# A unit's queries turned a second time with their maxima in two columns, and a planner that times loads

## What was changed

`collect` writes the two parts of a unit's maxima into columns 33 and 34 of the natural queries `q_nat`. "turn m" then turns the unit's queries again, in four transposes of 128x128 where one of 128x16 stood, and ScalarE copies the whole turned block of 128x512 over the unit's stacked queries, once the unit's last plain-score product is through. VectorE's copy of the turned maxima and the four transfers of each unit are gone; GpSimd clears the two columns before a new pair of queries is written. The planner gives stack and context loads times of arrival, holds plain scores, scores and projections back by them, and issues context loads behind a stack load or in a unit's first six tiles. The factors and the weight of layer 0's output are loaded ahead of the list, into room of their own; layer 1's value weight, x and the row biases are loaded at unit 3. The square root of the normalisation stands after the centring.

```diff
+        self.rows_at, self.stack_at, self.arrival = {}, {0: 0.0, 1: 0.0}, 0.0
+        self.todo, self.writes, self.ctx_loads = [], [], []
         self.stacked, self.next_stack = 1, None
         self.prologue()
         self.main()
...
-                self.slow += [("variance", b), ("root", b)]
-                self.slow += [("centre", b, r) for r in range(self.QT)] + [("inverse", b)]
+                self.slow += [("variance", b)] + [("centre", b, r) for r in range(self.QT)]
+                self.slow += [("root", b), ("time",), ("time",), ("inverse", b)]
                 self.slow += [("normalise", b, r) for r in range(self.QT)]
...
-                    self.ctx_now[c], self.ctx_since[c] = z + 1, self.now
-                    self.step("load ctx", z + 1, c)
+                    self.ctx_now[c], self.ctx_since[c] = z + 1, None
+                    self.ctx_loads.append((z + 1, c))
...
+        self.enter("half", half, max(self.ring_free[bank], self.stack_at[unit]))
...
+    LOAD_CTX, LOAD_STACK = 5500, 9000
     DRAIN, LOAD, HOP, SEEN = 70, 107, 100, 205
     SCORE, MAX, VALUE = 213, 168, 427
     EXP, REDUCE, AFTER = 493, 483, 90
-    TURN = {"turn q": 436, "turn m": 110, "turn o": 218, "turn att": 218, "turn x": 436, "turn mask": 436}
+    TURN = {"turn q": 436, "turn m": 436, "turn o": 218, "turn att": 218, "turn x": 436, "turn mask": 436}
...
+        if kind == "turn m":
+            self.rows_at[name[1]] = max(self.scalar_free, end + self.SEEN) + 700
         if kind == "turn m" and self.next_stack == name[1] + 2:
             self.load_stack()
-        if kind in ("turn att", "turn x"):
+        if kind in ("turn att", "turn x", "turn m"):
             self.scalar_free = max(self.scalar_free, end + self.HOP) + 600
             self.ring_free[bank] = self.scalar_free + self.HOP
...
-        self.step("load w", "wo")
-        self.step("load lora", "o")
...
-        self.step("load layer 1")
+        self.step("load wk1")
...
-            todo.append(((2 * pair - 2) * NT, (2 * pair - 3) * NT, ("q", pair)))
+            todo.append(((2 * pair - 2) * NT, (2 * pair - 3) * NT + 1, ("q", pair)))
...
-            return all(self.ctx_now[c] == z and (z == 0 or self.ctx_since[c] + 2 <= self.now) for c in chunks)
+            return all(self.ctx_now[c] == z and self.ctx_since[c] is not None and
+                       (not now or self.ctx_since[c] <= max(self.free)) for c in chunks)
...
-                assert self.ready(entry), (name, self.now)
-                self.todo.remove(entry)
-                self.todo.insert(0, entry)
-            self.background()
+                self.load_ctx()
+                assert self.ready(entry, False), (name, self.now)
+                self.background(entry)
+            else:
+                self.background()
...
+        if u == 3:
+            self.step("load layer 1")
...
-        self.step("stack", self.next_stack)
-        self.stacked, self.next_stack = self.next_stack, None
+        u = self.next_stack
+        self.step("stack", u)
+        if u >= self.L0 or u % 2 == 0:
+            self.arrival = max(self.arrival, max(self.free) + 2000) + self.LOAD_STACK
+        self.stack_at[u] = self.arrival
+        self.stacked, self.next_stack = u, None
+        self.load_ctx()
+    def load_ctx(self):
+        for z, c in self.ctx_loads:
+            self.step("load ctx", z, c)
+            self.arrival = max(self.arrival, max(self.free) + 2000) + self.LOAD_CTX
+            self.ctx_since[c] = self.arrival
+        self.ctx_loads = []
...
-        self.enter("half", half, self.score_free[n % 2])
+        self.enter("half", half, max(self.score_free[n % 2], self.rows_at[u]))
...
+        if self.next_stack is None and s % self.NT < 6:
+            self.load_ctx()
...
-            score_wait = max(0.0, self.score_free[(2 * s + half) % 2] - self.begins("half", half)) if score else None
+            score_wait = max(0.0, max(self.score_free[(2 * s + half) % 2], self.rows_at[u]) -
+                             self.begins("half", half)) if score else None
...
-                max(0.0, self.ring_free[self.ring_turn % len(self.ring_owner)] - self.begins("half", row))
+                max(0.0, max(self.ring_free[self.ring_turn % len(self.ring_owner)],
+                             self.stack_at[self.max_at[row] // (CHUNKS // 2)]) - self.begins("half", row))
...
-    NORM = {"sums": 950, "variance": 200, "root": 0, "centre": 620, "inverse": 200, "normalise": 620}
+    NORM = {"sums": 950, "variance": 200, "root": 0, "time": 0, "centre": 620, "inverse": 200, "normalise": 620}
...
-        m_nat = sb("m_nat", [P, 2, 2, 2, ROWS // 2], F32R)
...
-        few_rows = sb("few_rows", [32 + 2 * ROWS, T], F32R)
-        neg_row = few_rows[0:B, :]
-        m_turned = few_rows[32:32 + 2 * ROWS, 0:2 * P].rearrange("r (u n) -> r u n", u=2)
+        neg_row = sb("neg_row", [B, T], F32R)
         chunk_max = sb("chunk_max", [P, 2, 2, ROWS // 2, NM])
         neg_max = sb("neg_max", [P, 2, 2, ROWS // 2])
         recip = sb("recip", [P, 2, QT, GH])
         stats = sb("stats", [P, QT, 6])
         moments = sb("moments", [P, QT, 2])
         rstd = sb("rstd", [P, QT])
-        lora_a = att_t[0:RANK, :, :].rearrange("p k s -> p (k s)")
-        lora_b = att[0:RANK, :, :].rearrange("p q h -> p (q h)")
+        lora_a = [att_t[0:RANK, 2 * i:2 * i + 2, :].rearrange("p k s -> p (k s)") for i in range(2)]
+        lora_b = [att[0:RANK, i, :] for i in range(2)]
+        lora_a.append(xt_sb[0:RANK, 1, 0:2, :].rearrange("p k s -> p (k s)"))
+        lora_b.append(xt_sb[0:RANK, 1, 2:4, :].rearrange("p k s -> p (k s)"))
...
+        s_no_max = sem("s_no_max")
...
                     e.wait_ge(s_const, Q_NAT)
+                    if u >= 4:
+                        e.wait_ge(s_no_max, u // 2 - 1)
...
                     e.wait_ge(s_m_nat, u + 1)
-                    engine.transpose(ring[bank_of["turn m", u]][0:2 * ROWS, 0:P],
-                                     m_nat[:, u % 2, :, :, :].rearrange("p a b r -> p (a b r)").bitcast(F32),
-                                     ident[:, :]).then_inc(s_made["turn m"], 1)
+                    for j in range(2):
+                        for q in range(QT):
+                            n, at = q * 8 + GH * (u % 2) + 2 * j, (j * QT + q) * P
+                            done = engine.transpose(
+                                ring[bank_of["turn m", u]][:, at:at + P],
+                                q_nat[:, u // 2 % 2, n:n + 2, :].rearrange("p n r -> p (n r)").bitcast(F32),
+                                ident[:, :])
+                    done.then_inc(s_made["turn m"], 1)
...
-                    e.wait_ge(s_m[u % 3], 64 * (u // 3 + 1))
+                    e.wait_ge(s_taken["turn m"], u + 1)
...
+                elif kind == "read turn m":
+                    u, = a
+                    e.wait_ge(s_made["turn m"], u + 1)
+                    e.wait_ge(s_made["max"], max(made["max", u, half, CHUNKS // 2 - 1] for half in range(2)))
+                    engine.activation(q_stack[:, u % 3, :, :].rearrange("d j q -> d (j q)"),
+                                      ring[bank_of["turn m", u]][:, :], ACT.Copy).then_inc(s_taken["turn m"], 1)
...
-                    if u >= 3:
-                        e.wait_ge(s_m[u % 3], 64 * (u // 3))
...
                 elif kind == "collect":
                     u, = a
                     e.wait_ge(s_taken["max"], max(taken["max", u, half, CHUNKS // 2 - 1] for half in range(2)))
-                    if u >= 2:
-                        e.wait_ge(s_made["turn m"], u - 1)
                     engine.tensor_reduce(neg_max[:, u % 2, :, :], chunk_max[:, u % 2, :, :, :], AX.X, ALU.max,
                                          negate=True).then_inc(s_dve, 1)
                     e.wait_ge(s_dve, own + 1)
-                    engine.tensor_copy(m_nat[:, u % 2, :, 0, :], neg_max[:, u % 2, :, :]).then_inc(s_dve, 1)
+                    one = neg_max[:, u % 2, :, :].rearrange("p h (j q) -> p q j h", j=2)
+                    high, low = (q_nat[:, u // 2 % 2, :, XROW + 1 + part].rearrange("p (q g j h) -> p q g j h", q=QT, g=2, j=2)
+                                 [:, :, u % 2, :, :] for part in range(2))
+                    engine.tensor_copy(high, one).then_inc(s_dve, 1)
                     e.wait_ge(s_dve, own + 2)
-                    engine.tensor_tensor(m_nat[:, u % 2, :, 1, :], neg_max[:, u % 2, :, :],
-                                         m_nat[:, u % 2, :, 0, :], ALU.subtract).then_inc(s_m_nat, 1)
+                    engine.tensor_tensor(low, one, high, ALU.subtract).then_inc(s_m_nat, 1)
                     own += 2
-                elif kind == "read turn m":
-                    u, = a
-                    e.wait_ge(s_made["turn m"], u + 1)
-                    if u >= 2:
-                        e.wait_ge(s_m[(u - 2) % 3], 64 * ((u - 2) // 3 + 1))
```

(54 more changed lines are left out.)

## What the kernel has to compute

```python
# layer 0
q = hidden @ Wq + 2.0 * (hidden @ Aq @ Bq)      # k, v from the context, o likewise
scores = einsum('bhqd,bhtd->bhqt', q, k) / sqrt(HD)
attn = softmax(scores, axis=-1)                 # maxima of each row are taken off
x = hidden + _lora_linear(attn @ v, Wo, Ao, Bo)
# layer 1
Q, K, Vv = x @ Wq.T + bq, ctx @ Wk.T + bk, ctx @ Wv.T + bv
scores = where(mask, Q @ K.T / sqrt(HD), -inf)
x = x + (softmax(scores) @ Vv) @ Wo.T + bo
return (x - mu) / sqrt(var + 1e-05) * ln_g + ln_b
```

## Baseline

| | |
|---|---|
| time, median of 3 runs | 1789.26 us (1788.94 to 1792.16) |
| the profiled execution's own time | 1788.64 us |
| its span in the profile | 1786.9 us |
| TensorE (PE) busy | 1696.2 us, 95% |
| weight loads (PEld) busy | 1193.5 us, 67% |
| VectorE (DVE) busy | 1256.7 us, 70% |
| ScalarE (ACT) busy | 1022.5 us, 57% |
| GpSimd (POOL) busy | 176.3 us, 10% |
| share of TensorE in the chain that ended last | 86% |
| granted TensorE clock, mean | 0.972 |

### Profiler output for the unedited kernel

How to read it: one execution, slowest core, us unless ns; L and a number is a source line. 1 busy time by engine, 2 the same in 40 slices (tenths; PEclk the granted TensorE clock), 3 DMA queues, 4 the chain that set the end, 5 groups by cost and what they waited for, 6 DMA issues and landing times.

```text
span 1786.9 us, 43754 instructions
## 1 busy us (share of the span) xinstructions
PE 1696.2 (95%) x18340; PEld 1193.5 (67%) x18340; DVE 1256.7 (70%) x2743; ACT 1022.5 (57%) x1896; POOL 176.3 (10%) x260
## 2 busy tenths in 40 slices
PE   6799999999999999999999999998999989999996
PEld 4566666676656766665667777776777677777663
DVE  2667776777758788776765776776777767777661
ACT  0056665666656666665655655665666656666554
POOL 2010121102120001121201100000000000000000
PEclk9799999999999999999999999999999999999997
DMA  8832335212353222224433444442554245344310
GB/s 203 234 81 48 66 84 151 48 32 72 84 151 66 30 48 62 63 84 125 101 42 77 85 80 106 58 58 42 104 86 57 38 64 118 44 59 58 46 25 13
DMA packets 65029, 138.12 MB, mean 77 GB/s; under 512 B 12540, under 2 KB 49436, under 8 KB 64832
## 3 DMA queue, kind: packets, MB, share of 16 engines
q1 hardware_dynamic: 64832, 135.33, 37.6%
HBM read 97.84 MB, written 34.89 MB: 74 GB/s over the span
## 4 chain that ended last, share of the span: by engine, by line
PE 86%; DMA 5%; DVE 3%; ACT 2%; SPq 2%; issue 1%; POOL 0%; DVEq 0%; ACTq 0%; POOLq 0%
PE value L952 21%; PE ring L909 13%; PE work L840 12%; PE work L860 11%; PE score L934 8%; PE score L929 8%; PE work L885 3%; PE work L990 3%; DMA k_stack<-k_dram 2%; PE ring L897 2%; PE work L868 1%; DVE chunk_max L1130 1%; ACT p_sb L1028 1%; DMA ctx_sb<-ctxT 1%; PE ring L962 1%
## 5 line engine op out<-in xcount | busy, mean ns | idle before, releaser
L1028 ACT ACTIVATE p_sb<-score 124x512 f32<-124x512 f32 (+1 forms) x1664 | 931.8, 598 | 639.8 <-PE score L934 317.7
L1130 DVE TENSOR_REDUCE chunk_max<-ring 128x1 f32<-128x402 f32 x2048 | 1055.8, 569 | 202.3 <-PE ring L909 187.8
L909 PE MATMUL ring<-k_stack,q_stack 64*128 64x402 f32 x2048 | 780.6, 454 | 16.3 <-DMA k_stack<-k_dram 10.5
L952 PE MATMUL value<-p_sb,v_sb 124*32 124x256 f32 x6656 | 422.5, 389 | 0.2 <-ACT p_sb L1028 0.2
L909 PEld LDWEIGHTS ring<-k_stack,q_stack 64*128 64x128 f32 x2048 | 356.9, 188 | 86.4 <-DVE chunk_max L1130 32.3
L934 PE MATMUL score<-q_stack,k_stack 64*124 64x256 f32 (+1 forms) x1664 | 362.3, 324 | 23.8 <-DMA q_stack<-few_rows 15.4
L929 PE MATMUL score<-q_stack,k_stack 64*124 64x512 f32 (+1 forms) x832 | 381.3, 503 | 1.9 <-ACT p_sb L1028 1.5
L860 PE MATMUL work<-wv,ctx_sb 64*124 64x128 f32 x3840 | 371.3, 278 | 3.1 <-issue 1.6
L860 PEld LDWEIGHTS work<-wv,ctx_sb 64*124 64x124 f32 x3840 | 341.2, 185 | 13.3 <-PE work L860 7.1
L840 PE MATMUL work<-ctx_sb,wk 64*128 64x402 f32 x1280 | 309.2, 518 | 6.2 <-DMA ctx_sb<-ctxT 4.9
L952 PEld LDWEIGHTS value<-p_sb,v_sb 124*32 124x32 f32 x6656 | 190.9, 111 | 160.7 <-issue 54.0
(11 more groups left out here) (66 smaller groups left out, 553.4 us busy)
## 6 DMA issues: line engine op xcount, KB each, us to landing
k_stack<-k_dram SPq DMA_DIRECT2D x288, 200.1 KB
k_dram<-k_parts SPq DMA_DIRECT2D x60, 402.0 KB, 2.7
ctx_sb<-ctxT SPq DMA_DIRECT2D x24, 992.0 KB, 6.9
k_dram<-k_parts SPq DMA_DIRECT2D x20, 395.0 KB, 3.3
q_stack<-few_rows SPq DMA_DIRECT2D x256, 2.0 KB
wq<-l_Wq SPq DMA_DIRECT2D x2, 1024.0 KB, 12.7
xt_sb<-xT SPq DMA_DIRECT2D x4, 512.0 KB, 13.0
wo<-l_Wo SPq DMA_DIRECT2D x2, 1024.0 KB, 9.0
```

The lines of the kernel that those rows point to most:

```text
L909: engine.matmul(ring[bank_of["max", u, half, m]][:, 0:MW], q_stack[rows, u % 3, j, q * P:(q + 1) * P], k_stack[rows, 2 * (z % 3) + (u % 2 ...
L952: done = engine.matmul(value_bank[32 * j:32 * j + 32, 0:S], v_sb[0:tn, seq % 2, i, head * VW:head * VW + 32], p_sb[0:tn, (2 * n + j % 2) % ...
L1028: engine.activation(p_sb[0:tn, n % PLACES, :], score_bank[n % 2][0:tn, :], ACT.Exp, scale=SCALE).then_inc(s_exp, 1)
L1130: engine.tensor_reduce(chunk_max[:, u % 2, half, m // NM, m % NM:m % NM + 1], ring[bank_of["max", u, half, m]][:, 0:MW], AX.X, ALU.max)\
```

## A guess before measuring

TensorE was taken to bound the kernel (busy 403.39 of 420 us in the long middle). From 1789 us, plus 24 for the second turning, less 14, 9, 7 and 2 for ended waits, came 1781 us, range 1764 to 1802.

## Timing with the edit

New time over old: 0.9963, so close to no change.

The changed kernel takes 1782.06 us (median of 7 runs, 1780.03 to 1786.72), beside 1789.94 us for the kernel before in the same comparison. The ratio is 0.9963, with a 95% interval of 0.9950 to 0.9976: 6.6 us faster, within 4 to 9 (7.9 us between the medians).

What follows compares the result with a forecast made beforehand.

Steps and rivals of the forecast that it cites:

- TensorE bounds the kernel, and added work on it is paid: Whole TensorE list: added work is paid; turning the queries again adds 0.38 us for each of 64 units, 24 us.
- The early loads bring 9 us: Fold of the output weight: its 10.3 us wait for its factor behind a large load mostly ends, 9 us gained.
- The second turning ends waits worth 14 us and so costs 10 net: Scores: of 15.4 us in seven waits for transferred maxima, 14 us go, against 24 us of added TensorE work.
- The planner's times of arrival bring 7 us: Stacked keys: the planner's times of arrival end part of the 10.5 us of waits, say 7 us.
- The last 2 us: Few small waits for context and for the engines, and the later square root: may bring 2 us more.
- The strongest rival: Scores wait for ScalarE's copy behind its exponentials as long as for transfers; only the factor's wait goes: 1804 us; slower 0.26.

## Looking back

### Why the prediction came out right, and where two of its steps did not

The forecast was 1781 us and the kernel took 1782.06, against 1789.94 before. The total and the direction held. But two terms missed, with opposite signs; that they nearly cancelled, and that the total came within 1.1 us, is luck.

**TensorE bounds the kernel, and added work on it is paid: shown.** The forecast charged 0.38 us a unit, 24 us in all, for turning the queries a second time. With the four transposes of that turning done twice the kernel took 1810.61 us, 28.6 us more than the change, where the chain has 0.43 us for four more transposes, 27.5 us over 64 units. With the maxima put back on one narrow transpose and four transfers, under the changed planner, it took 1759.76 us, 22.3 us less. The 24 us stand, as a price of TensorE's work.

**The early loads bring 9 us: right, a little less.** With layer 0's output weight and its factors loaded late again, and layer 1's loads early, the kernel took 1789.09 us, 7.0 us more than the change, and TensorE waited 7.1 us for one factor. The Trainium skill, in "DMA: Bandwidth & Descriptors", section "Rules for kernel authors", advises issuing a transfer early and waiting for its semaphore late; TensorE's wait of 10.3 us for this factor in the kernel before, and its absence in the changed one, agree.

**The second turning ends waits worth 14 us and so costs 10 net: this step failed, by size and by sign.** The forecast counted only waits under their own name. On two lists made by a planner without any times of arrival, the kernel with transfers took 1794.58 us and the one with the second turning 1775.11. The turning brought 19.5 us net, so that on such a list the transfers had cost about 42 (19.5 and the 22 of TensorE's work). Of these 42, the trace names 30.1 us as waits for the transferred maxima; the kernel before had 18.3 of them. The forecast left out what a long wait does to the clock. The kernel before stands for 3.60 us near 310 us, and goes on at 1.2 GHz where it had run at 2.4. Without times, the kernel with transfers has a mean clock of 0.970 over 1792.4 us, the one with the turning 0.978 over 1773.9: about 107 and 78 us at 1.2 GHz. As TensorE does half the work in such time, this is worth up to 15 us, an estimate from these four numbers, and it fits that its busy time grew by 7.0 us only (1701.4 to 1708.4) where the turning adds 22 to 24. That the waits lowered the clock is argued from the order of the two in the trace; no run held the waits and changed the clock.

What the turning is worth hangs on the list: under the changed planner the same swap costs 22.3 us, more than the forecast's 10, because that planner had already put other work into the transfers' time.

**The planner's times of arrival bring 7 us: this step failed.** They do end the waits: with all of them taken out TensorE waits 11.7 us for stacked keys and their mask row, and in the changed kernel 1.5. But the kernel with all of them taken out took 1775.11 us, 7.0 us less than the change; its idle time is 8.0 us longer and its busy time 14.4 us shorter, with the same number of products. A wait that goes is not a gain when the order that ends it makes the same work longer. The loss lies in layer 1: from its first score to the last the change takes 856.6 us, the kernel without times 842.5, both at a clock of 0.99. With the maxima on their transfers, the times of stacks and context cost 11.8 us too (1759.76 against 1747.98 us), though a part of that goes with the clock (medians 0.9745 and 0.982). One of the planner's times did pay, where it had something to hide: with the maxima on their transfers and no times the kernel took 1794.58 us, and with the time of these transfers alone 1747.98.

**The last 2 us,** for small waits and the later square root, were not tested by themselves. The waits for context fell from 4.9 to 2.2 us.

**The main cause of the measured 6.6 us** is a trade on TensorE: idle time fell by 33.2 us, from 90.7 to 57.5, mostly by the waits for transferred maxima (18.3 us, 2.9 of it by weight loads), for the output factor (10.3) and for stacked keys (10.5), with some new short waits against them; busy time rose by 26.6 us, from 1696.2 to 1722.8. The second turning is 22 to 24 of these, and the order under the planner's times up to 14; against them stands the clock, whose mean rose from 0.972 to 0.980. What that is worth is an estimate: seven launches of the changed kernel, from 1786.72 us at 0.977 to 1780.03 at 0.982, differ by 1.3 us for each thousandth, so 0.008 is about 11 us.

By runs, the steps from before to after are these: early loads 7.0 us faster (measured by taking them out of the change); second turning in place of transfers 19.5 us faster on lists without times; planner's times 7.0 us slower. They add up to 19.5 us faster, and 7.9 us (of the medians) were measured. About 12 us the other way are left: the kernel with transfers and no times took 1794.58 us, 6.5 more than the kernel before beside it (ratio 1.0026, 1.0001 to 1.0051), though it has the early loads, worth 7. That remainder was not run by itself. It answers to the 11.8 us by which the waits for transferred maxima are longer (30.1 against 18.3 us) in the kernel with transfers and no times than in the kernel before. TensorE's lists in these two differ by what two small edits shift, and by nothing else: a pair's query projection allowed one tile later, and the square root's later place. That the shift in waits is all of the 12 us is argued, not shown.

**The strongest rival did not happen.** It was that scores would wait for ScalarE's copy as long as for the transfers, 1804 us. (That is 2 us above the top of the stated range, so the range did not cover it.) The profile after shows 0.2 us of such a wait in 64 units.

**What the trade missed.** The waits for transferred maxima needed no work of TensorE to end. With the old transfers, and a planner that holds a unit's scores until 3.9 us behind VectorE's copy, stacks and context untimed, the kernel took 1747.98 us, 34 us less than the change. Against the same kernel without that one time (1794.58 us) idle time fell from 91.0 to 59.4 us and busy time from 1701.4 to 1686.3. Part of the busy time is the clock: in the stretch from 880 to 1300 us the granted clock was 0.98 without the time and 1.00 with it.

**What stays open.** Which of the two times, of stacks or of context, costs the 7 to 12 us; and why the same products keep TensorE busy 14 us longer under them, at a mean clock of 0.980 against 0.978, so not for want of clock. The intervals of these two differences are wide, about 6 and 9 us either way, so the signs are better known than the sizes. How much of each difference the granted clock makes is open as well: the same kernel before took 1777.17 us in a launch at 0.974 and 1798.91 at 0.963.

### What to carry to other kernels

Where one engine is busy 95% of the time and its list is fixed ahead, first tell the planner how long a short transfer takes from the copy that feeds it to its landing, so that other work stands in that time; only then ask whether the transfer should go. Replace it by work of the bounding engine only if the work (here 22 to 24 us) is less than what is left of the wait after that. And judge a planner's change by the sum of busy and idle time, not by the waits that it ends: one order made TensorE's same work 14.4 us longer while it ended 8.0 us of idle time. Look at the granted clock of both kernels before dividing a difference among causes.

### What the runs showed of the hardware that was not expected

Short transfers of 2 KB between two places of the core's own memory held up a score by 3.9 us, more than half of it before the last one moved: issues in a row on one queue took 0.57 to 0.62 us each, and 1.6 us went by to the last landing.

TensorE's busy time is not fixed by its instructions: 18,532 products took 1708.4 us in one order and 1722.8 in another, at mean clocks of 0.978 and 0.980, and the waits alone did not tell which kernel was the faster.

A wait of TensorE can cost more than its length. In the kernel before, TensorE stood for 3.60, 3.79 and 3.91 us near 310, 522 and 1457 us, and each time the granted clock was 1.2 GHz when it went on. The changed kernel, whose longest wait behind its first 100 us is 2.5 us, spent about 30 us less at 1.2 GHz (about 71 us against 100).
